# Expert rows loaded in 32-element pieces and turned by VectorE in blocks of 32, in place of TensorE transposes

## The diff under test

Each tile now comes by eight DMAs into xs_t, one for each of two halves of the width and each of four partition quadrants, with pieces of 32 elements (128 B), and a ninth DMA brings the weight and token number of each row into meta_t. VectorE turns the 128 x 576 elements of xs_t in blocks of 32 x 32 into x_turned, in one instruction: before tile 0, and behind step 6 of each tile for the next one. ScalarE and VectorE make xt from x_turned in SBUF. The six TensorE transposes of a tile are gone, and with them their waits.

```diff
@@ -44,6 +44,9 @@
 EXPERT_TILES = (NTOK + TR - 1) // TR
 MAX_TILES = 2 * NTOK // TR + MIN_TILES * NE
 META = 2 * CH
+Q = 32
+NB = TR // Q
+LOADS = KC * P // Q + 1
 W_MAT = KC * FI
 
 L_COL = S_HEADS * KP
@@ -177,7 +180,9 @@
         kt = place("p (c n) -> p c n", c=KC, n=B * KP)
         assert places[0] <= 2 * NT * ROW
         early.close()
-        xs_t = sb("xs_t", [P, CH, ROW])
+        xs_t = sb("xs_t", [P, KC, NB, Q])
+        x_turned = sb("x_turned", [P, KC, NB, Q])
+        meta_t = sb("meta_t", [P, CH, 2])
         xt = sb("xt", [P, 2, KC, TR], F32R)
         sg = sb("sg", [P, 2, TR])
         hid = sb("hid", [P, 2, TR])
@@ -266,7 +271,7 @@
         split_hi = sem("split_hi")
         split_lo = sem("split_lo")
         xs_free = sem("xs_free")
-        xt_ps = sem("xt_ps")
+        xt_turned = sem("xt_turned")
         xt_hi = sem("xt_hi")
         xt_lo = sem("xt_lo")
         gu_ps = sem("gu_ps")
@@ -350,7 +355,12 @@
             def load_rows(row, t):
                 if not isinstance(t, int) or t > 0:
                     sp.wait_ge(xs_free, t + 1)
-                sp.dma_start(xs_t[0:TC, :, :], tile_of(row)).then_inc(in_xs, 16)
+                src = xs[bass.ds(row, TR), 0:D].rearrange("(b p) (k a j) -> k a p b j", p=Q, k=KC, j=Q)
+                for k in range(KC):
+                    for a in range(P // Q):
+                        sp.dma_start(xs_t[a * Q:(a + 1) * Q, k, :, :], src[k, a]).then_inc(in_xs, 16)
+                sp.dma_start(meta_t[0:TC, :, :], xs[bass.ds(row, TR), W_COL:W_COL + 2].rearrange("(c p) r -> p c r", c=CH))\
+                    .then_inc(in_xs, 16)
 
 
             for n in range(2):
@@ -363,7 +373,7 @@
             sp.wait_ge(tab_done, 1)
             load_rows(TR, 1)
 
-            sp.wait_ge(in_xs, 2 * 16)
+            sp.wait_ge(in_xs, 2 * LOADS * 16)
             for e in range(SP_PADS):
                 n = sp.value_load(cnt_i[0:1, e:e + 1], min_val=0, max_val=NTOK)
                 sp.dma_start(tile_of(n + e * REGION), pads).then_inc(pads_sent[0], 16)
@@ -737,8 +747,9 @@
 
 
             def upper_x(t, k):
-                act.wait_ge(xt_ps, 2 * t + (k + 1))
-                act.copy(xt[:, 0, k, :], ps[6 + k][:, 0:TR]).then_inc(xt_hi, 1)
+                if k == 0:
+                    act.wait_ge(xt_turned, t + 1)
+                act.copy(xt[:, 0, k, :], x_turned[:, k, :, :].rearrange("p b n -> p (b n)")).then_inc(xt_hi, 1)
 
             def silu(t, i):
                 act.wait_ge(gu_ps, IC * t + (i + 1))
@@ -1044,19 +1055,6 @@
 
 
 
-            def rows_t(t, first=False):
-                if first:
-                    pe.wait_ge(in_xs, 16 * (t + 1))
-                else:
-                    pe.wait_ge(in_xs, 16 * t + 2 * 16)
-                    pe.wait_ge(y2_done, 2 * t)
-                    pe.wait_ge(y2_act, t)
-                for k in range(KC):
-                    for c in range(CH):
-                        mm = pe.transpose(ps[6 + k][:, c * TC:(c + 1) * TC], xs_t[0:TC, c, k * P:(k + 1) * P],
-                                          ident[0:TC, 0:TC])
-                    mm.then_inc(xt_ps, 1)
-
             def gate_up(t, u, i):
                 if i > 1 or i == 1 and not isinstance(t, int):
                     pe.wait_ge(hid_done, IC * t + (i - 1))
@@ -1103,11 +1101,6 @@
                         down(t, u, i - 2)
                     if i == 3 and not first:
                         y_rows(t)
-                    if i == 6:
-                        if first:
-                            rows_t(1, True)
-                        else:
-                            rows_t(t)
                 down(t, u, IC - 2)
 
             def expert_first(e, u):
@@ -1121,7 +1114,6 @@
                 with pe.Fori(1, n) as i:
                     expert_tile(t + i, u, u)
 
-            rows_t(0, True)
             pe.wait_ge(split_lo, 6)
             pe.wait_ge(xt_lo, 1)
             expert_tile(0, 0, 1, True)
@@ -1417,18 +1409,25 @@
 
             def lower_x(t, k):
                 dve.wait_ge(xt_hi, 2 * t + (k + 1))
-                dve.tensor_tensor(xt[:, 1, k, :], ps[6 + k][:, 0:TR], xt[:, 0, k, :].bitcast(F32), ALU.subtract)\
+                dve.tensor_tensor(xt[:, 1, k, :], x_turned[:, k, :, :].rearrange("p b n -> p (b n)"),
+                                  xt[:, 0, k, :].bitcast(F32), ALU.subtract)\
                     .then_inc(xt_lo, 1)
 
+            def turn(t):
+                dve.wait_ge(in_xs, LOADS * 16 * t + LOADS * 16)
+                dve.transpose(x_turned[:, :, :, :].rearrange("p k b n -> p (k b n)"),
+                              xs_t[:, :, :, :].rearrange("p k b n -> p (k b n)")).then_inc(xt_turned, 1)
+
             def take_meta(t):
 
                 dve.tensor_scalar(meta[0:TC, bass.ds(META * t + META, CH)],
-                                  xs_t[0:TC, :, W_COL:W_COL + 1].rearrange("p c o -> p (c o)"), tg[0:TC, 1:2], None,
+                                  meta_t[0:TC, :, 0:1].rearrange("p c o -> p (c o)"), tg[0:TC, 1:2], None,
                                   ALU.mult)
                 dve.tensor_copy(meta[0:TC, bass.ds(META * t + META + CH, CH)].bitcast(I32),
-                                xs_t[0:TC, :, TOK_COL:TOK_COL + 1].bitcast(I32).rearrange("p c o -> p (c o)"))\
+                                meta_t[0:TC, :, 1:2].bitcast(I32).rearrange("p c o -> p (c o)"))\
                     .then_inc(xs_free, 1)
 
+            turn(0)
             for k in range(KC):
                 lower_x(0, k)
             settle()
@@ -1494,6 +1493,8 @@
                         y_back(t)
                     if i in (4, 5) and not first:
                         weigh(t, before, i - 4)
+                    if i == 6:
+                        turn(t + 1)
                 take_meta(t + 1)
 
             def expert_rest(e):
```

## The program it belongs to

```python
x = x + jnp.tanh(g_xattn[0]) * xattn(_layernorm(x), ctx_1024, mask, ...)
x = x + jnp.tanh(g_ffn[0]) * ffn(_layernorm(x), gate_w, wg, wu, wd)
...
def ffn(x, gate_w, wg, wu, wd):           # x: 2048 x 256
    top_v, top_i = jax.lax.top_k(x @ gate_w.T, 2)
    probs = jax.nn.softmax(top_v)
    combine = jnp.einsum('tk,tke->et', probs, jax.nn.one_hot(top_i, 8))
    for e in range(8):
        hidden = silu(x @ wg[e].T) * (x @ wu[e].T)      # 1024 wide
        out += combine[e][:, None] * (hidden @ wd[e].T)
```

## Baseline

| what | value |
|---|---|
| time, median of 3 runs | 534.05 us (532.93 to 534.76) |
| the profiled execution: its time, its span | 534.25 us, 532.7 us |
| mean granted TensorE clock | 0.975 of full speed |
| PE busy (share of the span) | 480.4 us (90%) |
| DVE busy | 325.6 us (61%) |
| ACT busy | 264.9 us (50%) |
| chain that ended last: PE, DVE, issue | 72%, 8%, 7% |
| DMA packets, under 512 B among them | 18977, 3520 |

### Its profile

The page is one execution under the profiler, slowest core; times in us unless marked ns, Lnnn a source line. Parts: engine busy times, 40 slices in busy tenths (PEclk is TensorE's granted clock), DMA queues, the critical chain, the costliest instruction groups (busy, mean ns, idle before and its releaser), DMA issues.

```text
span 532.7 us, 10825 instructions
## 1 busy us (share of the span) xinstructions
PE 480.4 (90%) x3439; PEld 445.2 (84%) x3440; DVE 325.6 (61%) x816; ACT 264.9 (50%) x586; POOL 203.6 (38%) x207
## 2 busy tenths in 40 slices
PE   1988989999998299999999999999999999999970
PEld 0555777787787199999999999999999999999960
DVE  4695776786876366466467467468458458444440
ACT  2445576566565264364465465455355355443430
POOL 6396544558776651124124024024033033033032
PEclk9999999999999679999999999999999999999995
DMA  8930000009011439226226225225325320120111
GB/s 275 341 122 1 1 0 2 2 21 355 22 41 62 175 118 348 74 45 201 76 46 186 93 47 172 102 45 174 104 45 171 108 45 10 34 45 12 29 23 15
DMA packets 18977, 50.45 MB, mean 95 GB/s; under 512 B 3520, under 2 KB 11584, under 8 KB 15616
## 3 DMA queue, kind: packets, MB, share of 16 engines
q1 hardware_dynamic: 8288, 19.87, 11.0%
q10 hardware_dynamic: 3168, 19.82, 10.8%
q0 software_dynamic: 7488, 10.35, 9.9%
HBM read 33.94 MB, written 16.62 MB: 95 GB/s over the span
## 4 chain that ended last, share of the span: by engine, by line
PE 72%; DVE 8%; issue 7%; POOL 6%; DMA 2%; ACT 2%; DVEq 0%; POOLq 0%; SPq 0%; ACTq 0%
PE ps L1068 39%; PE ps L1078 19%; PE ps L957 3%; PE ps L921 3%; PE ps L1091 2%; PE ps L1056 2%; PE ps L873 2%; POOL xs L486 1%; DVE mx L1255 1%; POOL p_sb L472 1%; DVE s_sb L1240 1%; PE ps L892 1%; POOL x_all L518 1%; DMA x_all<-in_x 1%; PE ps L832 1%
## 5 line engine op out<-in xcount | busy, mean ns | idle before, releaser
L1068 PE MATMUL ps<-xt,w_hi 128*128 128x288 f32 x1024 | 199.4, 299 | 1.3 <-issue 0.7
L571 POOL DMA_INDIRECT out<-y,idx x48 | 74.9, 1560 | 240.3 <-DVE y L1472 232.3
L1068 PEld LDWEIGHTS ps<-xt,w_hi 128*128 128x128 f32 x1024 | 156.6, 190 | 1.8 <-issue 1.8
L1078 PE MATMUL ps<-ht,w_hi 128*128 128x288 f32 x512 | 120.2, 295 | 0.8 <-DVE ht L1458 0.8
L1068 PE MATMUL ps<-xt,w_lo 128*128 128x288 f32 x512 | 110.2, 297 | 0.0
L1453 DVE TENSOR_TENSOR hid<-sg,ps 128x288 f32<-128x288 f32 x128 | 57.9, 452 | 71.0 <-ACT sg L745 70.8
L745 ACT ACTIVATE sg<-ps 128x288 f32<-128x288 f32 x128 | 52.8, 412 | 94.4 <-PE ps L1068 94.3
L1078 PEld LDWEIGHTS ps<-ht,w_hi 128*128 128x128 f32 x512 | 88.4, 188 | 1.0 <-DVE ht L1458 1.0
L1068 PEld LDWEIGHTS ps<-xt,w_lo 128*128 128x128 f32 x512 | 82.8, 190 | 0.0
L1458 DVE TENSOR_TENSOR ht<-hid,ht 128x288 fp32r<-128x288 f32 x128 | 58.3, 456 | 39.0 <-ACT ht L749 36.9
L749 ACT CAST ht<-hid 128x288 fp32r<-128x288 f32 x128 | 55.5, 434 | 42.0 <-DVE hid L1453 42.0
(11 more groups left out here) (154 smaller groups left out, 601.5 us busy)
## 6 DMA issues: line engine op xcount, KB each, us to landing
w_raw<-in_wg_t ACTq DMA_DIRECT2D x6, 1024.0 KB, 4.9
w_raw<-in_wu_t ACTq DMA_DIRECT2D x6, 1024.0 KB, 4.8
w_raw<-in_wd_t ACTq DMA_DIRECT2D x6, 1024.0 KB, 5.1
xs_t<-xs SPq DMA_DIRECT2D x17, 297.0 KB, 2.9
xs<-pad_rows SPq DMA_DIRECT2D x12, 297.0 KB, 9.4
x_all<-in_x SPq DMA_DIRECT2D x4, 512.0 KB, 7.2
w_raw<-in_wg_t SPq DMA_DIRECT2D x2, 1024.0 KB, 6.1
w_raw<-in_wu_t SPq DMA_DIRECT2D x2, 1024.0 KB, 9.1
```

The lines of the kernel that those rows point to most:

```text
L571: pool.indirect_dma_start(out_rows, bass.IndirectOffsetOnAxis(ap=idx[0:TC, c:c + 1], axis=0), y[0:TC, c, :], None, bounds_check=NTOK - 1, ...
L1068: mm = pe.matmul(ps[2 * (i % 2) + m][:, 0:TR], lhsT=w[:, m, k * FI + i * P:k * FI + (i + 1) * P], rhs=xt[:, part, k, :], start=(k == 0 and ...
L1078: mm = pe.matmul(ps[4 + c][:, 0:TR], lhsT=w[:, 2, j * D + c * P:j * D + (c + 1) * P], rhs=ht[:, part, j, :], start=(j == 0 and part == 0 a ...
```

## Timing with the edit

The edit hardly moved the run time (-0.4%).

| what | before | after |
|---|---|---|
| time, median of 8 runs each | 534.16 us (532.93 to 535.24) | 531.75 us (531.09 to 533.03) |
| ratio | 1 | 0.996, 95% interval 0.995 to 0.9971 |
| the profiled execution: its time, its span | 534.25 us, 532.7 us | 533.03 us, 531.4 us |
| PE busy | 480.4 us | 472.5 us |
| DVE busy | 325.6 us | 335.8 us |

The changed kernel is faster by 0.4%. First the middle of the expert part, as in the earlier trace rows: TensorE is no longer busy all the time.

What follows compares the result with a forecast made beforehand. The prediction took TensorE to bound the kernel where the change acts. From 534.05 us it took 8 off for transposes and added 0.5 for delays and 5.5 for the first load: 532.0 us, range 526.5 to 545.

Steps and rivals of the forecast that it cites:

- TensorE bounds the middle, so what leaves its queue shortens the kernel: Expert part: TensorE is busy for all of the 100 us from 300 to 400, so removed work shortens the kernel.
- A tile gives back 0.44 to 0.5 us, 8 us in all: Tiles without their six transposes: 7 us over 15 steady tiles, about 1 us from two cold ones at the start.
- 0.5 us in all for the delays that the turn makes: VectorE's added turn, about 0.7 us, slightly delays splitting the next tile's rows in weight-splitting tiles: 0.5 us in all.
- The first load lands 8 to 9 us after its issue in place of 2.9, which adds 5.5 us: First tile, where TensorE already waits for the load: nine DMAs land later than one, adding 5.5 us.
- the price of a packet, 40 to 60 ns: Row load: estimated 40 to 60 ns per 128 B packet, about 2,600 packets a tile, so 7 to 10 us.
- In steady state the load hides: Later tiles: the load of 7 to 10 us fits the some 17 us between a tile's end and the next's step 6.
- The strongest way to the other side, 555 us by packets of over 110 ns,: Loads outlast 17 us, TensorE waits 1 to 2 us in most tiles, first load costs 12 more; slower overall: chance 0.37.
- The sum: Whole kernel: 534.05 less 8 for transposes, plus 0.5 for delays and 5.5 for the first load, gives 532 us.

## Afterwards

### Why the forecast held, and which of its terms did not

The main cause of the gain: TensorE was the bound, and six transposes a tile left its queue. Over twelve middle tiles of the expert part, five of them tiles in which the next expert's weights are split, the changed kernel takes 239.31 us where the kernel before took 243.26, that is 0.33 us a tile, and about 5 us over the whole expert part. That is less than the 8 us that the transposes took, because waits that they had covered came to light. Of the 5 us 4.1 us are paid back at the first tile, where nothing hides the load. What stays is 2.4 us by the medians, 534.16 to 531.75 us.

Point by point:

- **TensorE bounds the middle, so what leaves its queue shortens the kernel.** This held. It was busy 100 of 100 us before, and each tile became shorter.
- **A tile gives back 0.44 to 0.5 us, 8 us in all.** As the price of the transposes this held, and was a little low: where nothing else binds a tile takes 19.73 us in the changed kernel and took 20.27 before, 0.54 us less. It did not all arrive, for the reason in the next step.
- **0.5 us in all for the delays that the turn makes.** This step failed. The turn itself was priced right, 0.77 us measured for about 0.7. But tiles that split the next expert's weights lose about 0.4 us each at their end (0.3 of a gap, 0.1 of slower products behind it) and the first tile 0.8 us, by the trace about 3.2 us over the seven of them, and the turn is not the first cause: with the turn moved up from behind step 6 of a tile's eight inner steps to behind step 3, the twelve tiles took 239.25 us, unchanged. The last thing that TensorE waits for in a tile is the lower part of the hidden values of step 6, which VectorE writes. The transposes had been standing between step 6 and the products that need it, and gave VectorE half a microsecond. Without them this wait is met only 0.58 us ahead of its matmuls, where it was 1.12 us. Behind the wait stand the register loads and the loop entry between an expert's first tile and the rest. A pause of 0.75 us on VectorE in the kernel before, ahead of that write, made a gap of the same kind with all transposes in place: 246.33 us for the twelve tiles and 538.83 us in all, against 243.26 and 534.07. Two moves in the changed kernel took the gap away in the middle tiles: the turn behind step 3, and, at step 6, the lower part of the hidden values ahead of the lower part of the weights. The twelve tiles then took 237.47 us, and the ratio to the kernel before went from 0.996 to 0.9925. The second move alone did not help (241.11 us), because the late turn then became the wait. So two limits stand one behind the other. That the time within the gap is spent on register loads and loop entry is inferred from where it stands and from its name in the profile, "issue"; no run changed the loop itself.
- **Not in the forecast: the end of tile 0.** TensorE stood there for 0.89 us before and stands for 1.69 us after. With both moves it is 1.49 us, with both moves and one load 0.86 us, with the second move alone 0.48 us, with the pause in the kernel before 2.09 us. The wait for step 6 has a part in it, as the pause shows; what the rest is stays open.
- **The first load lands 8 to 9 us after its issue in place of 2.9, which adds 5.5 us.** The place and the sign held, the size was off: it lands after 6.9 us and adds 4.1 us. The failed term is the price of a packet, 40 to 60 ns: the packets of the first load took 14 ns each (2736 of them, 30.3% of 16 engines' 8 us), the 2304 of 128 B among them 15 ns. Over the whole run SyncE's queue has 44,608 packets more with the same bytes, and its time rose from 938 to 1335 us (11.0% and 15.7% of 16 engines' spans), 9 ns for each packet more. The 4 us are the issues: nine of them, 0.49 us from one to the next where 0.32 was taken, and the last lands 3.0 us after it began, as a single large load did (2.9 us). With half of the first tile's pieces issued by ScalarE this load was there after 5.0 us. With one DMA in place of nine and the turn kept (the elements then out of order), the whole kernel took 528.36 us. The page "DMA: Bandwidth & Descriptors" of the Trainium skill, in "Why small descriptors are slow (HBM only)", states for trn2 a fixed overhead of about 3 cycles for each packet, and 32 bytes of descriptor metadata for each DMA operation. That packets cost something beyond their bytes agrees with the 9 ns here.
- **In steady state the load hides.** This held: with one DMA a tile the twelve tiles took 239.19 us, with nine 239.31 us. In a middle tile the nine-piece load began at 334.24 and had landed at 340.9 us, and the turn took it up at 350.34 us.
- **The strongest way to the other side, 555 us by packets of over 110 ns,** did not come near: it needed packets of 110 ns, and they took 15.
- **The sum, 532.0 us against 531.75 measured,** is closer than its terms, and that is luck. Transposes and delays were to bring 7.5 us and brought 5.1 in the profiled executions (0.17 in tile 0, 4.92 behind it), and the load was to cost 5.5 us and cost 4.1. The two errors, 2.4 and 1.4 us, point opposite ways. The third part is scatter: the stretch ahead of the expert part, which the change does not touch, differed by 0.64 us between the two profiled executions.

The turn itself goes with the page "VectorE: DVE Perf Modes" of the Trainium skill, section "The three transpose paths", which says that VectorE transposes blocks of 32 x 32 only; no run here tests that limit. In this kernel the blocks are put in place by the loads, eight for the quadrants and halves and a ninth for weights and token numbers. This case's trace shows the turn at 772 ns for 128 x 576 float32.

### What to carry to other kernels

Work that leaves the bounding engine also leaves the places where it gave other engines time, so ask of each wait behind the removed work how far ahead it was met, above all where a loop entry follows. Price a load in many pieces by the number of issues in a row as well as by its packets, and look for the one load that nothing hides. When one move to cure a gap brings nothing, look at the next wait that ends there: here an earlier turn alone and an earlier write of the hidden values alone brought nothing in the total, and together they took 1.8 us off twelve tiles.

### What the runs showed of the hardware

- A packet of 128 B took 15 ns in the trace, and over the whole run 44,608 packets more with equal bytes cost SyncE's queue 9 ns each, while each DMA issue took its place in a row for 0.49 us at the first tile (eight steps from 182.50 to 186.44 us).
- VectorE turned 128 x 576 float32 values in 770 to 778 ns in all 17 turns.
- In the middle tiles a wait met 1.12 us ahead of its matmuls left no gap behind a tile, one met 0.58 us ahead left 0.27 to 0.33 us, and one met 0.43 us ahead 0.49 to 0.59 us; behind each gap the products lost 0.10 us more.
- TensorE's granted clock was 0.50 (1.2 GHz) when the first product started, behind a wait in which the engine stood nearly idle, and rose to full speed 3.9 us later before and 2.8 us later in the changed kernel. Tile 0 took 21.54 and 21.37 us. The earlier rise is worth 0.55 us by estimate (1.1 us at half speed) and the transposes 0.44 us, and the longer gap at the tile's end took 0.80 us of that back.
- A load issued among weight loads and pad rows can land very late: the ninth piece of the second tile took 5.5 us in one execution and 12.5 us in another of a kernel with the same pieces there.
